# Edge loads of a graph network in 96 + 1 + part rows, and 180 instead of 156 edge columns scattered by GpSimd

### What does this kernel compute?

```python
def graph_conv(x, row, col, etype, W):          # row = src, col = dst of the edges
    idx = row * N_EDGE_TYPE + etype             # N_EDGE_TYPE = 7
    gathered = x[col]
    s = segment_sum(gathered, idx, N * N_EDGE_TYPE)
    cnt = segment_sum(ones, idx, N * N_EDGE_TYPE)
    return (s / maximum(cnt, 1)[:, None]).reshape(N, 7 * C) @ W

h = silu(dual_gn(x, batch0, gn1_w, gn1_b))
h = graph_conv(h, row, col, edge_type, conv1_w)
h = silu(dual_gn(h, batch0, gn2_w, gn2_b))
h = graph_conv(h, row, col, edge_type, conv2_w)
x = layernorm(x + (h + x))
x = layernorm(x + gat2(relu(gat1(x))))          # two attention layers over the same edges
```

### Which lines change?

A list of edges is loaded in three transfers (96 lines, one line, a part of a line) instead of two (97 lines, a part of a line), and the waits count accordingly. The rule for the scattered columns picks 6 of 13 instead of 2 of 5: 180 instead of 156, which leaves 211 instead of 235 for one-hots.

```diff
+EVEN = (LINES - 1) // 16 * 16
-SCATTERED = [c for c in range(USED - 1) if c % 5 in (1, 3)]
+SCATTERED = [c for c in range(USED - 1) if c * 6 % 13 < 6]
 SPREAD = [c for c in range(USED) if c not in SCATTERED]
...
-        v.wait_ge(src_in, 32)
+        v.wait_ge(src_in, 48)
...
-                v.wait_ge(type_in, 32)
+                v.wait_ge(type_in, 48)
...
-                v.wait_ge(dst_in, 32)
+                v.wait_ge(dst_in, 48)
...
 def load_lines(q, tile, edges, done):
 
-    whole = (LINES - 1) * LINE
-    q.dma_start(tile[0:LINES - 1, :], edges[0:whole].rearrange("(r e) -> r e", e=LINE)).then_inc(done, 16)
-    q.dma_start(tile[LINES - 1:LINES, 0:PARTIAL], edges[whole:].unsqueeze(0)).then_inc(done, 16)
+    for a, z in ((0, EVEN), (EVEN, LINES - 1)):
+        q.dma_start(tile[a:z, :], edges[a * LINE:z * LINE].rearrange("(r e) -> r e", e=LINE)).then_inc(done, 16)
+    q.dma_start(tile[LINES - 1:LINES, 0:PARTIAL], edges[(LINES - 1) * LINE:].unsqueeze(0)).then_inc(done, 16)
...
-        v.wait_ge(self.loaded, 64)
+        v.wait_ge(self.loaded, 96)
```

More of the change, by code:

```diff
@@ L504, in _ @@
                 sp.wait_ge(zeroed, 16)
-                sp.wait_ge(src_in, 32)
-                sp.wait_ge(type_in, 32)
+                sp.wait_ge(src_in, 48)
+                sp.wait_ge(type_in, 48)
                 sp.wait_ge(N.loaded, 32)
```

### What does the profiler show before the change?

How to read it: one execution, slowest core, us unless ns; L and a number is a source line. 1 busy time by engine, 2 the same in 40 slices (tenths; PEclk the granted TensorE clock), 3 DMA queues, 4 the chain that set the end, 5 groups by cost and what they waited for, 6 DMA issues and landing times. The chain is left out here.

```text
span 2794.6 us, 38238 instructions
## 1 busy us (share of the span) xinstructions
PE 2169.5 (78%) x8773; PEld 1381.4 (49%) x8773; DVE 1943.6 (70%) x6179; ACT 1051.1 (38%) x2364; POOL 1766.7 (63%) x1841
## 2 busy tenths in 40 slices
PE   5999946667766898888878678888886688788882
PEld 2455524534434444433333456666664566566661
DVE  6999768877766335755575557777778567777777
ACT  1677640000001331000000456666661655656553
POOL 0677067777775055777777277777773477777760
PEclk8899968787888999755675768888887778877886
DMA  2222223333333375333343344444441444444431
GB/s 84 67 81 93 89 82 105 105 105 105 105 105 104 119 230 166 105 106 105 105 142 105 100 132 139 132 138 137 133 123 30 140 138 131 138 132 139 130 107 46
DMA packets 160647, 320.00 MB, mean 115 GB/s; under 512 B 34422, under 2 KB 99877, under 8 KB 160492
## 3 DMA queue, kind: packets, MB, share of 16 engines
q0 software_dynamic: 85120, 222.23, 28.3%
q1 hardware_dynamic: 73634, 94.14, 10.1%
q10 hardware_dynamic: 1738, 1.83, 0.2%
HBM read 261.64 MB, written 56.43 MB: 114 GB/s over the span
## 5 line engine op out<-in xcount | busy, mean ns | idle before, releaser
L2024 POOL DMA_INDIRECT p_rows<-node_table,by_dst_take x832 | 790.6, 950 | 342.8 <-issue 246.1
L2239 PE MATMUL p_bank<-p_rows,p_hots 128*128 128x272 f32 x1664 | 597.0, 501 | 73.6 <-DVE p_rows L2064 72.6
L2055 DVE TENSOR_TENSOR acc<-acc,p_bank 128x272 f32 x832 | 358.6, 431 | 250.6 <-issue 123.5
L871 POOL DMA_INDIRECT a_rows<-feature_table,by_src_take x416 | 398.4, 958 | 208.6 <-issue 120.3
L1862 POOL DMA_INDIRECT a_rows<-feature_table,by_src_take x416 | 401.8, 966 | 158.7 <-issue 125.0
L641 DVE TENSOR_TENSOR acc<-acc,a_bank 128x256 f32 x832 | 348.8, 419 | 189.4 <-PE a_bank L1962 126.3
L2239 PEld LDWEIGHTS p_bank<-p_rows,p_hots 128*128 128x128 f32 x1664 | 367.4, 241 | 189.3 <-issue 80.8
L1962 PE MATMUL a_bank<-a_rows,a_hots 128*128 128x256 f32 x832 | 376.6, 567 | 67.1 <-DMA a_rows<-feature_table,by_src_take 25.9
L617 DVE TENSOR_SCALAR a_hots<-col,by_src_local,weight 128x128 f32<-128x128 f32 x848 | 296.4, 351 | 103.8 <-issue 59.1
L903 PE MATMUL a_bank<-a_rows,a_hots 128*128 128x256 f32 x832 | 302.2, 487 | 81.5 <-DMA a_rows<-feature_table,by_src_take 46.1
L1962 PEld LDWEIGHTS a_bank<-a_rows,a_hots 128*128 128x128 f32 x832 | 177.6, 258 | 266.3 <-DVE a_hots L617 184.7
(11 more groups left out here) (453 smaller groups left out, 2986.1 us busy)
## 6 DMA issues: line engine op xcount, KB each, us to landing
p_lists<-local_rows SPq DMA_DIRECT2D x52, 512.0 KB
feature_table<-f_y SPq DMA_DIRECT2D x25, 896.0 KB, 4.1
feature_table<-a_y SPq DMA_DIRECT2D x25, 896.0 KB
a_rows<-feature_table,by_src_take POOLq DMA_INDIRECT x832, 2.7
p_rows<-node_table,by_dst_take POOLq DMA_INDIRECT x832
node_table<-h SPq DMA_DIRECT2D x10, 660.0 KB
x_sb<-in_x SPq DMA_DIRECT2D x1, 3072.0 KB
out<-x_sb SPq DMA_DIRECT2D x4, 640.0 KB
```

Source lines behind the costliest of these rows:

```text
L871: pool.indirect_dma_start(rows[:, c % RING, :], None, table, bass.IndirectOffsetOnAxis(ap=E.take[:, c:c + 1], axis=0)).then_inc(arrived[c ...
L2024: pool.indirect_dma_start(rows[:, c % SLOTS, 0:HROW], None, node_table, bass.IndirectOffsetOnAxis(ap=E.take[:, c:c + 1], axis=0)).then_inc ...
L2055: v.tensor_tensor(part, part, banks[c % BANKS][:, 0:ACCW], ALU.add).then_inc(added, 1)
L2239: pe.matmul(banks[c % BANKS][:, 0:ACCW], hot[:, c % SLOTS, :], rows[:, c % SLOTS, :], start=True, stop=True).then_inc(summed, 1)
```

### How long did it take before?

| what | value |
|---|---|
| time, median of 3 runs | 2803.18 us (2796.66 to 2807.23) |
| profiled execution, time and span | 2796.61 us, 2794.6 us |
| busy over the span: PE, DVE, ACT, POOL | 78%, 70%, 38%, 63% |
| scatters of GpSimd (L961) | 156, first start 76.2 us, last start 280.6 us |
| busy in 125 to 175 us: PE, DVE, ACT, POOL | 50.00, 45.58, 36.75, 38.11 us |
| busy in 275 to 300 us: PE, DVE, ACT, POOL | 25.00, 22.02, 18.05, 5.00 us |
| busy in 300 to 325 us: PE, DVE, ACT, POOL | 25.00, 22.51, 17.72, 0.00 us |
| VectorE in the second convolution, wait for PE a_bank at 1051.56 us | 37.09 us |

### What was predicted before the run?

The prediction saw VectorE's waits for edge loads bounding the start and busy TensorE bounding the typed features. Gains of 17 + 8 = 25 us took 2803 to 2778 us, range 2765 to 2790.

### What happened to the run time?

Change in run time: -1.3%.

The kernel takes 2765.81 us (median of 4 runs, 2764.38 to 2770.88) against 2801.15 us before (4 runs, 2796.66 to 2807.23). The ratio is 0.9873 with a 95% interval of 0.9852 to 0.9893: 35 us faster, where 25 were forecast. The profiled executions span 2765.1 and 2794.6 us. All engines do nearly the same work as before, so the gain is to be looked for in waits.

A forecast was written before the change was run, and what follows sets the result against it.

The forecast's parts named there:

- the loads that it called hidden: Second convolution's loads of src and dst: claimed hidden, as VectorE waits 37 us for TensorE there anyway; no gain counted.
- The wait at the start: Before the first gather: src read at about 5 us, 13 us earlier, types 5 us more; 17 us gained after allowing one.
- the 25 GB/s slices: Traffic while src and dst load and between node loads: read as 97-row transfers not shared among the 16 DMA engines.
- The node loads: At the start: some 3.2 MB at about 300 GB/s land near 16 us, TensorE wants them near 19; one microsecond allowed.
- 97 isn't a multiple of 16: Reason given for the slow edge-list loads: 97 rows are not shared among 16 DMA engines, 96 should be.
- The columns: Typed features on TensorE: 24 one-hot columns fewer at 0.347 us take 8.3 us off; GpSimd's added scatters still end earlier.
- The way to miss that was named: Edge-list loads: if 96 rows spread no better, the third transfer eats its time, only 8 us remain, 2795 us.

### Why was the prediction right, but for the loads that it called hidden?

The main cause of the 35 us (2801.15 to 2765.81 us) is that a list of edges no longer travels as one transfer of 97 rows. With the split loads alone the kernel took 2777.86 us, 23.7 us less than the 2801.57 measured beside it; with the shift of columns alone it took 2794.01 us, 7.6 us less.

**The wait at the start: right.** The prediction read the 25 GB/s slices as transfers that stay on one DMA engine, put the first reading of src at about 5 us and the gain of this stretch at 17 us. VectorE read src at 4.50 us instead of 18.12, the wait of 5.24 us for the types vanished, and the first placement one-hot came 18.7 us earlier. Of these 18.7 some 2 to 3 us are a luckier clock in that one execution: with spread loads the one-hot came at 56.8 us there and at 59.2 to 59.7 us in the three other kernels, against 74.8 and 75.5 us with 97 rows, so that the gain is 15 to 19 us and the forecast of 17 lies in it. The node loads did not become a wait: in both kernels TensorE's transposes of the nodes follow directly on those of the edges (37.20 us behind 36.84 before, 17.47 behind 17.07 after). What the prediction had wrong here is only its reason, "97 isn't a multiple of 16": with the lists cut after row 90, which isn't one either, src was read at 4.63 us and the kernel took 2766.53 us; cut after row 89 it was read at 17.56 us and the kernel took 2794.25 us. So it is not the multiple of 16 that decides; the two counts that were spread, 96 and 90, have divisors of 16 and 15, and the two that weren't are primes. The Trainium skill has the rule ("DMA: Bandwidth & Descriptors", section "Why a DMA increments its semaphore by 16 and not by 1"): a transfer runs on the largest number of engines up to 16 that divides the slowest dimension of both its sides, which makes 1 for 97 and 89 rows, 15 for 90 and 16 for 96. The four measured cases agree with it, though they alone would also fit a rule of even and odd counts.

**The columns: right.** 24 columns fewer on TensorE, at 0.347 us each, were to take 8.3 us. The stage went from 270.96 to 262.79 us, 8.2 us, and 24 more scatters were hidden behind TensorE as forecast.

**The second convolution: the step that failed.** The prediction held that the same loads there are hidden, since VectorE waits 37 us for TensorE later in that stage anyway. They were not hidden: the features took 155.5 us instead of 162.4, and the kernel was 6.9 us further ahead behind them. Over all the kernels profiled they took 155.5 to 155.7 us with spread loads and 160.7 to 162.4 with 97 rows, so the step is worth 5 to 7 us. The 37 us say that VectorE has slack at that point; they don't say that TensorE never waits for VectorE before it. It does: ahead of one product TensorE waits for VectorE's maxima of the needs, and VectorE reaches these only after the code of the edges, for which it waited 17.3 us on src. TensorE stood still for 3.9 us, and then ran about 6 us at a granted clock of 0.50 (1.2 GHz): 6 us at half the clock do the work of 3 us at the full one, so 3 more were lost, and 3.9 + 3 is what was gained. With those two loads alone put back to 97 rows, the wait (3.6 us), a granted clock of 0.60 in the 4 us behind it and features of 160.8 us came back, and the kernel took 2775.13 us. There the low clock was shorter: 4 us at 0.60 lose 1.6 us, and 3.6 + 1.6 are nearly the 5.3 us by which those features were longer than with all loads spread.

**The way to miss that was named.** The prediction named 2795 us for the case that the large transfer isn't spread. With 96 rows it was; cut after row 89 it wasn't, and the kernel took 2794.25 us.

**The sum.** The start, the columns and the second convolution bring 18.7 + 8.2 + 6.9 = 33.8 us in the pair of profiles. Their spans differ by 29.5 us, and the medians by 35.3. The differences between these figures lie in stages that the change doesn't touch, most of it in the first attention pass, which took from 552 to 557.5 us over the kernels profiled; I take them for scatter. The measured 2765.81 us lies just inside the low end of the range (2765 to 2790), and two of its four executions, at 2764.38 and 2764.69 us, lie outside. That the range held is luck in part: the missed step of 5 to 7 us is about half of the 12 us by which the kernel undercut the forecast of 2778.

### What carries over to other kernels?

Look at the row count of every transfer that something waits for: with the large primes 89 and 97 it ran at 25 GB/s here, and a cut that left a large part with a divisor of 15 or 16 let the traffic reach some 350 GB/s, at the price of one small transfer more. Slices of steady 25 GB/s in the traffic beside a waiting engine are the sign to look for. Before a late load is called hidden, walk the waiting engine's program forward from that load: every result that another engine needs before the engine's known slack is delayed with it, and a short stop of TensorE may cost more in clock: here 1.6 and 3 us behind stops of 3.6 and 3.9 us.

### What did the runs show of the hardware that was not expected?

Transfers of a prime row count added up, from both queues. SyncE's src and ScalarE's dst were issued within 0.2 us of each other, and together they flowed at 22 to 26 GB/s, so that src, 194 KB, took not 8 but some 16 us by the time its reader started. The Trainium skill has the reason in the same section of "DMA: Bandwidth & Descriptors": a transfer of k engines from these queues takes the lowest-numbered k, so that all transfers of one engine meet on the same one. This trace agrees, as the sum of two lists at 25 GB/s (15.9 us) fits the landing at 18 us and one list alone (7.9 us) doesn't.

The slow transfers also held up the issue of what stood behind them. The timeline of the kernel before, 0 to 60 us:

```profile
4.10 14.68 SPq L348 DMA_DIRECT2D z_type_l<-in_edge_type  x1
...
18.83 9.07 SPq L488 DMA_DIRECT2D x_sb<-in_x  x3
```

The part of a row of the types occupied SyncE's queue for 14.68 us, and the node loads behind it were issued at 18.83 us; after, at 3.14 us.

The granted clock in the first 60 us differs between runs of the same instructions there. The windows of 30 to 40 us read so in the profile of the full change, and so in that of the same kernel with only the second convolution's two loads put back to 97 rows (the granted clock stands third from the end):

```profile
30.00:40.00 10.00, 8.17 (x27) 2.51 (x26) 9.58 (x19) 2.99 (x5) 0.00 (x0) 0.75 0.00 0
```

```profile
30.00:40.00 10.00, 9.87 (x27) 3.34 (x26) 7.83 (x15) 3.12 (x6) 0.00 (x0) 0.50 0.00 0
```

The first had its first one-hot at 56.8 us, the second at 59.4, so some 2.5 us of the start go with the clock and not with the code. The products of TensorE there agree: the third of those that rank the edges starts at 27.40 and at 27.51 us, and the eleventh, behind the stretch in which the clocks differ, at 35.35 and at 37.98.
